# Attention's two layer norms from one set of statistics, with the rows scaled and shifted on ScalarE

## The chip, the cores and the metric

The kernel runs on one core of a Trainium2 chip. The metric is the device time of one execution in microseconds, the median of several runs. Durations inside the kernel come from one profiled execution.

## The reference

Three sublayers work on 2048 rows of 128 numbers, in fp32. `_layernorm` has no weights; the attention block norms its own input again, with weights.

```
x = x + 0.5 * ffn(layernorm(x))           # mixture of 7 experts, top 1, and a shared expert
x = x + block(layernorm(x), ...)          # z = layernorm(x) is the block's input
x = x + 0.5 * ffn(layernorm(x))           # the same weights again

block(z):
  h  = layernorm(z) * norm1_w + norm1_b
  Q, K, V = projections of h to 16 heads of 8, rotary on Q and K
  attn = softmax(Q K^T / sqrt(8), causal, window of 125) V
  z  = z + (attn wo^T) * ls1
  h2 = layernorm(z) * norm2_w + norm2_b
  return z + (gelu(h2 w1^T + b1) w2^T + b2) * ls2
```

In both norms the variance has eps = 1e-5 added ahead of the root. If x has mean m and variance v, then z = (x - m) / sqrt(v + eps) has mean 0 and variance v / (v + eps), so that layernorm(z) = (x - m) / sqrt(v (1 + eps) + eps^2). Both norms can thus be had from m and v.

## The kernel before, in words

Four stages follow one another: `moe` (first FFN), `attention`, `ffn` (the block's own FFN) and `moe` again. A tile is 128 rows (16 tiles, `NT`), a chunk is four tiles (`CH`, four chunks). The change lies in `attention` alone.

The attention stage handles 64 units (`NK`), four per query tile, each of four of the 16 heads. For a unit k TensorE computes `scores(k)`, on which VectorE takes row maxima (`scores` on VectorE, L1084); GpSimd splits a tile's maxima into three bf16 parts (`max_split`, L933 to L936); TensorE turns them (`max_turn`, L1161), ScalarE evicts them (L965), SyncE puts them into rows of the q stack (`max_rows`). Eight units later TensorE lays down the masks (`mask`, L1218) and the transposed scores less the maxima (`turned`, L1238), ScalarE takes their exponential in two instructions (L988), and TensorE multiplies with V one unit later (`values`, L1255). After a tile's four units its output is copied by ScalarE (`drain`, L977) and goes through three jobs (`out(t, 0..2)`): a turn back (L1169) that VectorE divides by the sums (L1058, L1061), a turn (L1172) that ScalarE evicts (L971), a product with wo (L1174) that VectorE adds to z (L1066).

`max_turn`, `v`, `out`, `turn`, `proj` and `turn2` all use one PSUM bank, `pM` (`att_jobs` in the trace). They are numbered in the order of the timeline, and TensorE starts a job only when `s_free` says that the job before it has been evicted (`start`).

`attention_timeline()` builds one list of events, each with a time and a priority, and sorts it by these two; events that are equal in both stay in the order of insertion, where `max_turn` of a tile t > 3 comes after `norm` of a tile before it. Every engine walks this one list and executes the events that it has a function for, each in program order on its own queue. A norm has five steps: `norm(c, 0)` combines the first FFN's result into x and takes statistics of x (VectorE), then the power -1/2 (GpSimd, L921); `norm(c, 1)` writes z (L1025), takes statistics of z, and a second power follows; `norm(c, 2)` writes h, which `turn(c)` (L1136) transposes and ScalarE evicts with the norm's weights (L951). `norm(c, 3)` and `norm(c, 4)` are the second norm of the block: statistics of z after attention with a power, and h; `turn2(c)` (L1143) turns it, ScalarE evicts it (L992). The places come from these tables, in units of half a score step:

```
MAX_AT, V_AT = 10.5, 17.0
NORM2_AT = (4.5, 8.5, 12.0)
NORM_AT = ((-3, -2, -1), (-15, -14, -10), (-14, -4, -1), (-14, -2, 0))
```

What comes ahead of `scores(0)` is the early list: chunk 0 is done between the last steps of the shared expert (`pe_up`, `act_silu`, `dve_mult`, `pe_down`), written out by hand; norm and `turn(1)` of chunk 1 follow, behind 56 matmuls that keep TensorE busy (`keep_busy`, L91) while the stacks are loaded by SyncE (L891). In the list around the change the events are, for example: turned 21, norm(0,4), max_turn 6, values 20, out(4,0); and: turned 23, turn2(0), norm(3,1), turned 24, norm(3,2), v 6, drain 5, turned 25, max_turn 7, turn 3, values 24, out(5,0).

## Time and profile before

| | us |
|---|---|
| median of 3 runs | 525.8 (523.48 to 533.06) |
| the profiled execution | 526.61 |
| its span, first to last instruction | 524.8 |
| TensorE matmul busy | 437.4 (83%) |
| VectorE busy | 288.9 (55%) |
| ScalarE busy | 197.0 (38%) |
| GpSimd busy | 165.8 (32%) |
| mean granted TensorE clock | 0.934 of full |

In the rows, PE is TensorE's matmuls, PEld its weight loads, DVE is VectorE, ACT is ScalarE, POOL is GpSimd and SPq the queue of SyncE. A row of the timeline gives the start and the duration in us, the engine, the line of the kernel, the operation, what it writes and reads, and in brackets how long the engine had been idle before it and what ended that. Rows with xN are N instructions in succession, drawn together from the first start to the last end. Instructions of one engine overlap a little, as the end of one lies under the start of the next.

### The profile page before, as it was taken

Reading aid. Unit: us, or ns where it says so; the run is one execution under the profiler, and the core shown is the slowest. Engines: PE = TensorE matmul, PEld = TensorE weight load, DVE = VectorE, ACT = ScalarE, POOL = GpSimd, SP = SyncE. Lnnn points to the kernel's source line nnn. Section 1 sums busy time; section 2 is a strip of 40 time slices with the busy share of each in tenths; the row PEclk is TensorE's granted clock in tenths of the full one; section 3 lists DMA queues with packets and bytes.
Section 4 is the critical chain, followed back from the end, with each engine's and each line's share of the span. In section 5 each row is a group of like instructions: output and inputs, shape, how many; then the busy total and the mean of one; then the engine's idle time right before and its main releaser. Section 6 shows DMA issues by size and latency. Waiting matters only on the chain. (4 is left out here: it accounts for less than half of the span.)

```text
span 524.8 us, 12635 instructions
## 1 busy us (share of the span) xinstructions
PE 437.4 (83%) x4883; PEld 317.1 (60%) x4883; DVE 288.9 (55%) x1141; ACT 197.0 (38%) x440; POOL 165.8 (32%) x222
## 2 busy tenths in 40 slices
PE   0978999998997777876788887869777798999996
PEld 0836699994552235444454555545566356999984
DVE  7442255553794887578666667314444332555535
ACT  1211245543200035444545556555323122445530
POOL 4056023333151461362155101005230470233330
PEclk9979999999997689997899799999896799999999
DMA  9994930002714023022003100000000014000024
GB/s 243 162 360 130 289 84 27 27 26 71 192 26 136 1 64 103 3 74 65 2 4 95 43 5 4 4 2 1 2 0 1 25 53 115 17 21 27 26 63 124
DMA packets 42860, 35.64 MB, mean 68 GB/s; under 512 B 4752, under 2 KB 37392, under 8 KB 42704
## 3 DMA queue, kind: packets, MB, share of 16 engines
q1 hardware_dynamic: 40080, 29.42, 21.8%
q0 software_dynamic: 2432, 5.00, 3.0%
q8 instruction: 39, 0.64, 0.5%
q10 hardware_dynamic: 288, 0.40, 0.3%
q14 instruction: 21, 0.17, 0.1%
HBM read 17.28 MB, written 11.05 MB: 54 GB/s over the span
## 5 line engine op out<-in xcount | busy, mean ns | idle before, releaser
L988 ACT ACTIVATE att_shared_aT<-att_turned 128x512 f32<-128x512 f32 (+1 forms) x128 | 68.0, 585 | 70.0 <-PE att_turned L1238 70.0
L1084 DVE CUSTOM_DVE_ANT_0 att_shared_sg<-att_scores,masks 128x188 bf16<-128x188 f32 (+2 forms) x272 | 78.4, 338 | 13.7 <-PE att_scores L1203 10.9
L617 PE MATMUL m_bank<-m_xsT,m_expert_up 128*128 128x128 f32 x704 | 85.5, 275 | 0.0
L617 PEld LDWEIGHTS m_bank<-m_xsT,m_expert_up 128*128 128x128 f32 x704 | 82.0, 192 | 0.0
L168 POOL DMA_INDIRECT m_results<-expert_results,row_of_slot x44 | 42.2, 958 | 90.3 <-ACT expert_results L377 87.6
L512 DVE TENSOR_TENSOR m_aT<-m_bank,m_sg 128x512 f32<-128x512 f32 x44 | 30.4, 691 | 62.3 <-ACT m_sg L388 62.3
L627 PE MATMUL m_bank<-m_expert_down,m_aT 128*128 128x128 f32 x352 | 46.7, 276 | 1.0 <-DVE m_aT L512 1.0
L1255 PE MATMUL att_out<-att_shared_aT,att_v_ones 128*16 128x128 f32 x992 | 42.0, 288 | 3.4 <-issue 2.7
L627 PEld LDWEIGHTS m_bank<-m_expert_down,m_aT 128*128 128x128 f32 x352 | 42.8, 192 | 1.4 <-DVE m_aT L512 1.4
L325 POOL DMA_INDIRECT m_sorted_rows<-h_rows,m_put_at x32 | 31.2, 974 | 37.6 <-DVE m_put_at L472 28.4
L146 DVE TENSOR_TENSOR m_shared_aT<-m_bank,m_sg 128x512 f32<-128x512 f32 x24 | 16.4, 690 | 43.3 <-ACT m_sg L139 39.2
L358 ACT ACTIVATE m_xsT<-m_bank 128x128 f32<-128x128 f32 x44 | 12.2, 277 | 66.5 <-PE m_bank L606 65.4
L120 PE MATMUL m_bank<-moe_hT,Wg_s 128*128 128x512 f32 x48 | 30.6, 726 | 6.9 <-DVE m_shared_aT L146 6.9
L139 ACT ACTIVATE m_sg<-m_bank 128x512 f32<-128x512 f32 x24 | 14.3, 597 | 56.1 <-PE m_bank L121 56.1
L1203 PE MATMUL att_scores<-att_k_stack,att_q_stack 64*64 64x188 bf16 (+2 forms) x512 | 23.5, 259 | 5.9 <-DVE att_mx L1084 5.9
L921 POOL TENSOR_TENSOR att_rstd<-att_mv,consts 128x4 f32<-128x4 f32 x11 | 11.2, 1015 | 54.6 <-DVE att_mv L1040 54.6
L1255 PEld LDWEIGHTS att_out<-att_shared_aT,att_v_ones 128*16 128x16 f32 x992 | 22.5, 99 | 9.3 <-issue 3.7
L121 PE MATMUL m_bank<-moe_hT,Wu_s 128*128 128x512 f32 x48 | 28.2, 672 | 0.0
L370 ACT ACTIVATE m_expert_down<-Wd 128x512 f32 x44 | 27.4, 623 | 0.1
L388 ACT ACTIVATE m_sg<-m_bank 128x512 f32<-128x512 f32 x44 | 25.9, 590 | 3.4 <-PE m_bank L617 3.4
L492 DVE COPY m_expert_up<-Wu 128x512 f32 x44 | 26.4, 600 | 0.0
L131 PEld LDWEIGHTS m_bank<-Wd_s,m_shared_aT 128*128 128x128 f32 x192 | 22.2, 192 | 6.4 <-issue 4.2
(169 smaller groups left out, 741.7 us busy)
## 6 DMA issues: line engine op xcount, KB each, us to landing
att_k_stack<-att_split SPq DMA_DIRECT2D x24, 128.0 KB, 2.4
att_q_stack<-att_split SPq DMA_DIRECT2D x24, 128.0 KB, 2.5
m_sorted_rows<-m_xs SPq DMA_DIRECT2D x2, 1419.0 KB, 16.8
m_xs<-m_sorted_rows SPq DMA_DIRECT2D x4, 516.0 KB, 5.4
m_results<-zeros SPq DMA_DIRECT2D x2, 1024.0 KB, 8.8
z_rows<-m_results SPq DMA_DIRECT2D x8, 256.0 KB, 3.8
Wg<-L_ffn_Wg SPq DMA_DIRECT2D x1, 1792.0 KB, 20.3
Wu<-L_ffn_Wu SPq DMA_DIRECT2D x1, 1792.0 KB, 17.7
```

The costliest lines, as they stand in the source:

```text
L120: pe.matmul(self.pG[k % 2], self.W.Wgs[:, P * j:P * j + P], self.hT[:, self.rows(c)], start=True, stop=True)
L121: pe.matmul(self.pU[k % 2], self.W.Wus[:, P * j:P * j + P], self.hT[:, self.rows(c)], start=True, stop=True).then_inc(self.up_done, 1)
L168: pool.indirect_dma_start(C.y_dram[tag], bass.IndirectOffsetOnAxis(C.row_of[:, i:i + 1], 0), C.ys[:, i % 4, :], None).then_inc(C.y_stored[ ...
L325: pool.indirect_dma_start(C.hs_dram[tag], bass.IndirectOffsetOnAxis(put_at[:, t:t + 1], 0), C.h_numbered[:, t, :], None).then_inc(s_scat, 16)
L370: act.activation(wdn[:, i % 2, :], W.Wd[:, bass.ds(expert[i] * HID, HID)], ACT.Copy).then_inc(e_wdn, 1)
L492: dve.tensor_copy(wup[:, i % 2, k, :], w[:, bass.ds(expert[i] * HID, HID)]).then_inc(e_wup, 1)
L512: dve.tensor_tensor(aT[:, i % 2, :, :], pU[i % 2][:, :].rearrange("p (c r) -> p c r", r=P), sg[:, i % 2, :].rearrange("p (c r) -> p c r", ...
L617: last = pe.matmul(bank_of[i % 2][:, P * c:P * c + P], wup[:, i % 2, k, P * c:P * c + P], xsT[:, i % 2, :], start=True, stop=True)
L627: last = pe.matmul(pY[i % 2][:, 0:P], aT[:, i % 2, c, :], wdn[:, i % 2, P * c:P * c + P], start=c == 0, stop=c == HC - 1)
L988: act.activation(dst, src, ACT.Exp).then_inc(s_exp, 1)
L1084: last = dve.tensor_tensor_reduce(junk[rows, n % 4, keys], pS[bank % 3][rows, i, keys], band[rows, keys], 1.0, -3e38, ALU.add, ALU.max, mx ...
L1255: last = pe.matmul(pO[32 * g:32 * g + 2 * HD, P * b:P * b + P], va[:, (t - s) % 3, 4 * b + g, :], pt[:, (2 * k + r) % 4, i, s, :], start=s ...
```

## The change

The statistics of z are no longer taken. `norm(c, 0)` computes two variances from those of x, v + eps and v (1 + eps) + eps^2, and minus the mean; GpSimd raises both to -1/2 in one instruction of 8 elements per row (before, 4) and multiplies them with minus the mean. With these scales and shifts z and h are each written straight from x, four instructions per chunk, on ScalarE with `activation(Identity, scale, bias)`. h comes first (step 1), z second (step 2). Only h of chunk 0 stays on VectorE, and its `dve_mult(4)` now stands ahead of it. h of the second norm (step 4) is on ScalarE too, from a scale and a shift that GpSimd makes from new statistics as before. VectorE waits for z (`s_z`) ahead of the residual add of each chunk's first tile. One number in `NORM_AT` goes from -14 to -13.

```diff
--- before.py
+++ after.py
@@ -684,7 +684,7 @@
 NORM2_AT = (4.5, 8.5, 12.0)
 
 
-NORM_AT = ((-3, -2, -1), (-15, -14, -10), (-14, -4, -1), (-14, -2, 0))
+NORM_AT = ((-3, -2, -1), (-15, -13, -10), (-14, -4, -1), (-14, -2, 0))
 TURN_AT = (0, -4, 1.0, 2.5)
 PROJ_AT = ((6, 7, 14, 15), (-1, 1.5, 9, 10), (6, 7, 14, 14), (6, 7, 14, 15))
 SPLIT_AT = ((9.2, 16.4, 0), (4.7, 12.2, 2), (9.2, 17.2, 0), (9.2, 17.2, 0))
@@ -776,6 +776,12 @@
         stats = sb("stats", [P, NT, 6])
         mv = sb("mv", [P, NT, 2])
         rstd = sb("rstd", [P, NT])
+        shift = sb("shift", [P, NT])
+        minus_mean = sb("minus_mean", [P, NT])
+        both_var = sb("both_variances", [P, NCH, 2, CH])
+        both_rstd = sb("both_rstds", [P, NCH, 2, CH])
+        both_shift = sb("both_shifts", [P, NCH, 2, CH])
+        minus_half = sb("minus_half", [P, 2 * CH])
         h, hT = C.h, C.hT
         paired = sb("paired_weights", [D, 4, D])
         part = sb("rope", [P, 2, 2, 512])
@@ -801,8 +807,9 @@
         s_p = sem("pool_chain")
         s_var = sem("var_ready")
         s_rstd = sem("rstd_ready")
+        s_h0 = sem("first_h_ready")
         s_h = sem("h_ready")
-        s_hT = sem("hT_ready")
+        s_z = sem("z_ready")
         s_fill = [sem(f"stack_rows_filled{k}") for k in range(2)]
         s_va = sem("v_ones_set")
         s_comb = sem("combined")
@@ -914,12 +921,20 @@
             norms = [0]
 
             def norm(c, s):
-                if s in (2, 4):
+                if s in (1, 2, 4):
                     return
                 norms[0] += 1
+                tiles = slice(CH * c, CH * c + CH)
                 pool.wait_ge(s_var, norms[0])
-                pool.tensor_tensor(rstd[:, CH * c:CH * c + CH], mv[:, CH * c:CH * c + CH, 1],
-                                   C.c[:, Consts.HALF:Consts.HALF + CH], ALU.pow).then_inc(s_rstd, 1)
+                if s == 0:
+                    ch.link(pool.tensor_tensor(both_rstd[:, c, :, :], both_var[:, c, :, :],
+                                               minus_half[:, :].rearrange("p (k t) -> p k t", k=2), ALU.pow))
+                    pool.tensor_tensor(both_shift[:, c, :, :], both_rstd[:, c, :, :],
+                                       minus_mean[:, tiles].unsqueeze(1).to_broadcast([P, 2, CH]), ALU.mult
+                                       ).then_inc(s_rstd, 1)
+                else:
+                    ch.link(pool.tensor_tensor(rstd[:, tiles], mv[:, tiles, 1], minus_half[:, 0:CH], ALU.pow))
+                    pool.tensor_tensor(shift[:, tiles], rstd[:, tiles], minus_mean[:, tiles], ALU.mult).then_inc(s_rstd, 1)
 
             def do_split(c, which, i):
                 if (c, which) != (0, 1):
@@ -935,6 +950,7 @@
                 ch.link(pool.tensor_copy(p2, rest))
                 pool.tensor_tensor(p3, rest, p2, ALU.subtract).then_inc(s_ms, 1)
 
+            ch.link(pool.memset(minus_half[:, :], -0.5))
             for i in range(NS - LEFT, NS):
                 scatter_result(pool, C, "m1", i)
             pool.wait_ge(C.s_w2, 16 * C.N_W2)
@@ -950,6 +966,25 @@
                 act.wait_ge(s_full, job[("turn", c)] + 1)
                 act.activation(hT[:, 512 * c:512 * c + 512], pM[:, :], ACT.Identity,
                                scale=W.n1w[:, 0:1], bias=W.n1b[:, 0:1]).then_inc(s_free, 1)
+
+            norm_nth = {}
+            for e in timeline:
+                if e[0] == "norm" and e[2] in (0, 3):
+                    norm_nth[e[1], e[2]] = len(norm_nth) + 1
+
+            def norm(c, s):
+                if s in (0, 3) or (c, s) == (0, 1):
+                    return
+                act.wait_ge(s_rstd, norm_nth[c, 3 if s == 4 else 0])
+                for t in range(CH * c, CH * c + CH):
+                    if s == 4:
+                        src, dst, scale, bias = z, h, rstd[:, t:t + 1], shift[:, t:t + 1]
+                    else:
+                        k, n = 2 - s, t - CH * c
+                        src, dst = x_sb, z if s == 2 else h
+                        scale, bias = both_rstd[:, c, k, n:n + 1], both_shift[:, c, k, n:n + 1]
+                    last = act.activation(dst[:, t, :], src[:, t, :], ACT.Identity, scale=scale, bias=bias)
+                last.then_inc(s_z if s == 2 else s_h, 1)
 
             def v(t):
                 act.wait_ge(s_full, job[("v", t)] + 1)
@@ -996,10 +1031,11 @@
                 shared.act_silu(act, k)
             turn(0)
             shared.act_silu(act, shared.steps - 1)
-            walk(early[early.index(("turn", 0)) + 1:], {"turn": turn})
+            norm(0, 2)
+            walk(early[early.index(("turn", 0)) + 1:], {"turn": turn, "norm": norm})
             act.wait_ge(s_va, 1)
             walk(main, {"turn": turn, "v": v, "max_turn": max_turn, "out": out, "turned": turned,
-                        "turn2": turn2, "drain": drain})
+                        "turn2": turn2, "drain": drain, "norm": norm})
 
         @block.vector
         def _(dve):
@@ -1019,15 +1055,13 @@
                                                  ALU.mult, ALU.add).then_inc(s_comb, 1)
                     dve.wait_ge(s_comb, hi)
                 if s in (1, 2, 4):
-                    dve.wait_ge(s_rstd, norms[0])
-                    for t in range(lo, hi):
-                        src, dst = (x_sb[:, t, :], z[:, t, :]) if s == 1 else (z[:, t, :], h[:, t, :])
-                        last = dve.tensor_scalar(dst, src, mv[:, t, 0:1], rstd[:, t:t + 1],
-                                                 ALU.subtract, ALU.mult)
-                    if s != 1:
-                        last.then_inc(s_h, 1)
-                        return
-                    ch.link(last)
+                    if c == 0 and s == 1:
+                        dve.wait_ge(s_rstd, norms[0])
+                        for t in range(lo, hi):
+                            last = dve.tensor_scalar(h[:, t, :], x_sb[:, t, :], mv[:, t, 0:1], both_rstd[:, 0, 1, t:t + 1],
+                                                     ALU.subtract, ALU.mult)
+                        last.then_inc(s_h0, 1)
+                    return
                 if s == 3:
                     dve.wait_ge(s_free, job[("out", c * CH + CH - 1, 2)] + 1)
                 src = x_sb if s == 0 else z
@@ -1037,7 +1071,13 @@
                 for t in range(lo, hi):
                     last = dve.bn_aggr(mv[:, t, :], stats[:, t, :])
                 ch.link(last)
-                dve.tensor_scalar(mv[:, lo:hi, 1], mv[:, lo:hi, 1], EPS, None, ALU.add).then_inc(s_var, 1)
+                dve.tensor_scalar(minus_mean[:, lo:hi], mv[:, lo:hi, 0], -1.0, None, ALU.mult)
+                if s == 0:
+                    dve.tensor_scalar(both_var[:, c, 0, :], mv[:, lo:hi, 1], EPS, None, ALU.add)
+                    dve.tensor_scalar(both_var[:, c, 1, :], mv[:, lo:hi, 1], 1.0 + EPS, EPS * EPS,
+                                      ALU.mult, ALU.add).then_inc(s_var, 1)
+                else:
+                    dve.tensor_scalar(mv[:, lo:hi, 1], mv[:, lo:hi, 1], EPS, None, ALU.add).then_inc(s_var, 1)
                 norms[0] += 1
 
             def proj(c, s):
@@ -1063,6 +1103,8 @@
                                       ).then_inc(s_free, 1)
                 if s == 2:
                     dve.wait_ge(s_full, job[("out", t, 2)] + 1)
+                    if t % CH == 0:
+                        dve.wait_ge(s_z, t // CH + 1)
                     dve.tensor_tensor(z[:, t, :], pM[:, 0:P], z[:, t, :], ALU.add).then_inc(s_free, 1)
 
             def scores(k):
@@ -1097,10 +1139,9 @@
             for k in range(4):
                 shared.dve_mult(dve, k)
             norm(0, 0)
+            shared.dve_mult(dve, 4)
             norm(0, 1)
-            shared.dve_mult(dve, 4)
             shared.dve_add(dve, 0)
-            norm(0, 2)
             shared.dve_mult(dve, 5)
             shared.dve_mult(dve, 6)
             shared.dve_mult(dve, 7)
@@ -1118,7 +1159,7 @@
 
             nth_norm = {}
             for e in timeline:
-                if e[0] == "norm" and e[2] in (2, 4):
+                if e[0] == "norm" and e[2] in (1, 4) and e[1:] != (0, 1):
                     nth_norm[e[1], e[2]] = len(nth_norm) + 1
 
             def start(e):
@@ -1131,7 +1172,10 @@
 
             def turn(c):
                 start(("turn", c))
-                pe.wait_ge(s_h, nth_norm[c, 2])
+                if c == 0:
+                    pe.wait_ge(s_h0, 1)
+                else:
+                    pe.wait_ge(s_h, nth_norm[c, 1])
                 for j in range(CH):
                     last = pe.transpose(pM[:, P * j:P * j + P], h[:, CH * c + j, :], ident)
                 last.then_inc(s_full, 1)
```

## Rows read from the trace of the kernel before

**Rows 1.** The page's busy time of each engine, with share of the span.
```profile
PE 437.4 (83%) x4883; PEld 317.1 (60%) x4883; DVE 288.9 (55%) x1141; ACT 197.0 (38%) x440; POOL 165.8 (32%) x222
```

**Rows 2.** Waits, 167 to 335 us: who for whom, total us, times, longest.
```profile
ACT att_shared_aT L988 <- PE att_turned L1238: 65.4, 45, 3.1
...
PE att_scores L1203 <- DVE att_mx L1084: 5.9, 7, 1.4
```

**Rows 3.** Timeline of TensorE: gaps behind VectorE's norm blocks.
```profile
193.78 0.53 PE L1203 MATMUL att_scores<-att_k_stack,att_q_stack 64*64 64x188 bf16 x8 [1.37 <-DVE att_mx L1084]
...
205.78 0.36 PE L1203 MATMUL att_scores<-att_k_stack,att_q_stack 64*64 64x188 bf16 x8 [0.80 <-DVE att_mx L1084]
...
238.66 0.48 PE L1172 MATMUL att_jobs<-consts,att_shared_aT 128*128 128x128 f32 x1 [3.72 <-DVE att_shared_aT L1061]
```

**Rows 4.** Timeline around norm(3,1) and norm(3,2), TensorE and ScalarE.
```profile
254.87 0.24 PE L1201 MATMUL att_scores<-att_k_stack,att_q_stack 64*64 64x124 bf16 x4 [1.29 <-DVE att_mx L1084]
...
256.44 0.22 PE L1161 MATMUL att_jobs<-identb,att_mx_parts 128*48 128x128 bf16 x1 [1.03 <-POOL att_mx_parts L936]
257.02 0.83 PE L1136 MATMUL att_jobs<-consts,h_rows 128*128 128x128 f32 x4 [0.36 <-ACT att_mx_rows L965]
...
252.49 1.08 ACT L988 ACTIVATE att_shared_aT<-att_turned 128x512 f32<-128x512 f32 x2
```

**Rows 5.** Timeline around norm(0,4) and max_turn(6), TensorE and ScalarE.
```profile
245.98 0.22 PE L1161 MATMUL att_jobs<-identb,att_mx_parts 128*48 128x128 bf16 x1 [0.81 <-POOL att_mx_parts L936]
...
246.69 0.66 PE L1169 MATMUL att_jobs<-consts,att_shared_sg 128*128 128x128 f32 x4
...
245.33 1.08 ACT L988 ACTIVATE att_shared_aT<-att_turned 128x512 f32<-128x512 f32 x2
...
246.30 0.26 ACT L965 ACTIVATE att_mx_rows<-att_jobs 48x128 bf16<-48x128 bf16 x1
```

**Rows 6.** Timeline of TensorE at the turn of chunk 2.
```profile
207.75 0.66 PE L1136 MATMUL att_jobs<-consts,h_rows 128*128 128x128 f32 x4 [0.47 <-ACT att_v_ones L958]
```

**Rows 7.** Stretches: length, busy us (instructions) by engine, clock, DMA share, GB/s.
```profile
292.00:298.00 6.00, 5.63 (x94) 3.63 (x94) 3.21 (x19) 2.45 (x5) 0.20 (x1) 0.50 0.01 2
...
300.00:324.00 24.00, 19.31 (x526) 13.22 (x529) 15.62 (x102) 14.77 (x35) 1.66 (x8) 1.00 0.02 5
324.00:330.00 6.00, 4.53 (x139) 3.13 (x129) 5.59 (x35) 3.46 (x9) 1.79 (x5) 1.00 0.01 4
```

**Rows 8.** Groups by line and shape: busy us, mean ns, idle before.
```profile
L988 ACT ACTIVATE att_shared_aT<-att_turned 128x512 f32<-128x512 f32 x120 | 65.3, 599 | 64.4 <-PE att_turned L1238 64.4
...
L921 POOL TENSOR_TENSOR att_rstd<-att_mv,consts 128x4 f32<-128x4 f32 x11 | 11.2, 1015 | 54.6 <-DVE att_mv L1040 54.6
...
L971 ACT ACTIVATE att_shared_aT<-att_jobs 128x128 f32<-128x128 f32 x16 | 4.5, 284 | 5.6 <-PE att_jobs L1172 5.6
...
L934 POOL TENSOR_TENSOR att_mx_rest<-att_mx,att_mx_parts 128x16 f32<-128x16 f32 x16 | 3.5, 218 | 1.3
...
L951 ACT ACTIVATE moe_hT<-att_jobs,n1b_col,n1w_col 128x512 f32<-128x512 f32 x4 | 3.1, 776 | 22.5 <-PE att_jobs L1136 22.5
...
L1371 ACT ACTIVATE moe_hT<-ffn_bank 128x512 f32<-128x512 f32 x3 | 1.8, 597 | 14.6 <-PE ffn_bank L1394 14.6
```

**Rows 9.** Chunk 1 ahead of the first scores; last, a group of transfers to landing.
```profile
157.76 1.02 POOL L921 TENSOR_TENSOR att_rstd<-att_mv,consts 128x4 f32<-128x4 f32 x1 [4.53 <-DVE att_mv L1040]
158.38 3.86 SPq L891 DMA_DIRECT2D att_q_stack<-att_split  x6
...
162.58 1.11 DVE L1025 TENSOR_SCALAR h_rows<-z_rows,att_mv,att_rstd 128x128 f32<-128x128 f32 x4 [1.13 <-POOL att_rstd L921]
...
163.84 0.63 PE L1136 MATMUL att_jobs<-consts,h_rows 128*128 128x128 f32 x4 [1.67 <-DVE h_rows L1025]
...
167.34 0.43 PE L1203 MATMUL att_scores<-att_k_stack,att_q_stack 64*64 64x64 bf16 x8
...
att_q_stack<-att_split SPq DMA_DIRECT2D x24, 128.0 KB, 2.5
```

## Prediction

> **What bounds the kernel now.** I read the page's busy shares first: TensorE is busy for 83% of the span, VectorE for 55%, ScalarE for 38% [rows 1]. The change touches only the attention stage, from about 131 to 345 us. Next I read who waited for whom while scores are computed, 167 to 335 us. ScalarE's exponentials wait 65.4 us for TensorE; TensorE's scores wait 5.9 us for VectorE, in 7 places [rows 2]. So TensorE has the long list, and what counts is each gap in front of one of its instructions. Going through the timeline I find three kinds. VectorE is inside a norm block when row maxima or a reciprocal are due: 1.37 us at 193.78, 0.80 at 205.78, 3.72 at 238.66 [rows 3], 1.29 at 254.87 [rows 4]. The maxima's split on GpSimd is late, as it stands behind a power or a late VectorE: 1.03 us at 256.44 [rows 4], 0.81 at 245.98 [rows 5]. Or ScalarE still holds the job bank `pM`: 0.47 us at 207.75 [rows 6]. A gap can cost twice: from 292 to 298 us, after a row of gaps, the granted clock is at its lower level (0.50, 1.2 GHz), from 300 to 324 us at its upper one [rows 7].
>
> **What one operation costs.** Four of the norm's 128x128 `tensor_scalar` take 1.11 us on VectorE [rows 9]. The trace has no ScalarE instruction of 128x128 with a scale and a bias from SBUF, so I bound it. A plain copy of 128x128 takes 284 ns, one of 128x512 takes 597 ns, and the 128x512 one with scale and bias columns 776 ns [rows 8], 179 ns or 1.3 times more. If the 179 ns belong to the instruction, the small one takes 463 ns; if they grow with the elements, 369 ns; at the least 284 ns. Two exponentials of 599 ns [rows 8] stand as 1.08 us together [rows 5], so neighbours overlap by 0.12 us. Four in a row, a block, take 4 x 0.463 - 3 x 0.12 = 1.5 us; the ends are 0.8 us and, with some 26 ns more for an SBUF source, 1.6 us. I take 1.5 us, as two columns to be fetched are the same work at any width.
>
> The Trainium skill (ScalarE: Activation LUTs, "What ACT_TABLE_LOAD costs") gives 186 ns plus 0.833 ns per element, 93 ns more for each column operand, and an overlap of 93 ns. By it a block is an estimated 1.64 us and the sum below would be some 0.6 us higher. For the 776 ns row [rows 8] it says 799 ns, so the trace agrees within 3%.
>
> On GpSimd the power of 4 elements takes 1.015 us, against 0.22 us for a small difference [rows 8]. Its 8-element form lies between 1.0 us (all fixed) and 0.22 + 2 x 0.79 = 1.8 us (all in the elements). I take 1.8 us, since only the slower end can matter. The new product adds about 0.3 us with its wait. On VectorE each new 4-element instruction adds 0.1 to 0.17 us.
>
> **Part by part.**
> - *Chunk 0.* VectorE loses four `tensor_scalar` and a set of statistics, but it waits there for `dve_mult(4)`, whose input comes from TensorE. The order mult, add, h becomes mult, h, add, of the same length, and `pe_up(7)` still waits for the mult behind them. A later GpSimd result has some 1.5 us of cover. z of chunk 0 runs on an idle ScalarE. 0 us.
> - *Chunk 1, the start of the scores.* Before, the first power starts at 157.76, then come z, new statistics and a second power; h runs from 162.58, the turn starts at 163.84 and the first scores, behind a projection at the low clock, at 167.34 [rows 9]. The six q-stack transfers are issued from 158.38 to 162.24, and one lands in 2.5 us [rows 9]: 164.7 us is the floor. After: power 158.0 to 159.8, product to 160.1, h on ScalarE to 161.6, z there to 163.1. The turn follows the busy matmuls that end at 162.2 and is done at 162.8; its eviction starts at 163.1 behind z and ends at 163.9; the projection, the clock still high, ends about 164.8; scores from 165.2. Gain 2.1 us (ends 1 and 2.6). The next units are bound by VectorE, so the gain stays.
> - *norm(2,0), before 193.78.* Two more small instructions on VectorE ahead of awaited maxima: +0.2 us. The longer power and the product hold back two split pieces and the maxima's split by up to 1.3 us, of which 0.9 us is slack: +0.3 us. Together +0.5 us (0.2 to 0.8).
> - *norm(2,1) and norm(2,2), 202 to 208 us.* VectorE loses some 2.5 and 1.1 us, and the 0.80 us gap goes. But on ScalarE the h block stands behind turned(6), which costs turned(7) 0.2 us, and the z block behind turned(7): it ends near 206.8, two exponentials follow, and the v eviction ends at 208.2 instead of 207.7. The turn of chunk 2, at 207.75 now, waits for just that [rows 6]. A ScalarE gap takes the place of the VectorE one: +0.5 us (-0.4 to 0.7).
> - *norm(3,0), before 238.66.* The same two instructions ahead of the 3.72 us gap [rows 3]: +0.2 us.
> - *norm(c,4), three times (about 246, 291 and 328 us).* The timeline has norm(0,4) at 58.5 and `max_turn` of tile 6 at 58.5 as well, the norm first. So on ScalarE the block comes behind the exponentials of turned(21) and ahead of the eviction of the turned maxima. That eviction starts at 246.30 now, right behind the exponentials, and TensorE's next job at 246.69 needs the bank that it frees [rows 5]: slack 0.1 us. With the block between, it ends at 246.3+1.5+0.3 = 248.1. That is +1.4 us, and GpSimd's 0.3 us is hidden below it. VectorE's saved 1.1 us buys nothing there, since its next work waits for that same job. The two other places have the same order and slack. 3 x 1.4 = +4.2 us (3 x 0.7 to 3 x 1.5).
> - *norm(3,1) and norm(3,2), 252 to 258 us.* VectorE loses 3.6 us, and with it the gaps of 1.29 and 1.03 us [rows 4]. ScalarE's order becomes: turn2(0) evicted at 252.5, h block 254.0, two exponentials (they start at 252.49 now [rows 4]) 255.0, z block 256.5, v 256.7, drain 257.2, two exponentials 258.2, maxima 258.5. The turn of chunk 3 starts behind that; now it starts at 257.02 [rows 4]: +1.5 us (0 to 1.8).
> - *Waits and order.* `z_ready` stands ahead of the residual add of each chunk's first tile, on VectorE, with scores queued behind it; z of chunk 2 is done near 207 us and first asked for near 295. SyncE's queue is not moved. The changed number in `NORM_AT` (-14 to -13) passes no other event. 0 us.
>
> Sum without the clock: -2.1+0.5+0.5+0.2+4.2+1.5 = +4.8 us.
>
> **The clock.** From 292 to 298 us 94 matmuls took 5.63 us at 0.50; at 1.00 the mean is 19.31/526 = 37 ns, which makes 3.45 us for 94. So six us at the low level cost 2.2 us [rows 7]. From 324 to 330 us, with gaps much like those at 245 us, the clock stayed at 1.00 [rows 7]. The change puts 1.4 us more idle time right into that stretch and into the one at 246 us, and lengthens the gap at 208 us. I take one more full low stretch, or two short ones: +2.2 us (0 to 6.6). Total +7.0 us on the profiled execution's 526.6 us: 533.6 us. That execution lies 0.8 us above the median of 525.8 us, so the forecast is 532.8 us, with 526 to 539 as its own range (all low ends give 0, all high ones 13).
>
> **Rivals.**
> - *ScalarE's idle time takes the blocks* (not slower). It is idle for 65.4/45 = 1.5 us ahead of a pair of exponentials [rows 2] and 38% busy [rows 1]. Then the start gains 2.1 us, the gaps of 0.80, 1.29 and 1.03 us go, and a short low-clock stretch of some 1.2 us with them: 525.8-6.4 = 519.4 us. Against it: the rows at 246.30 and 246.69 leave no idle time at that place [rows 5]. It decides where the block adds under 0.3 us to that eviction. Chance 0.15.
> - *Small blocks, steady clock.* A block is 0.8 to 1.1 us and no further stretch goes low: start -2.1, maxima 2.1 to 3, chunk 3 0.3, others 0.5, in sum 1 to 2: about 527 us. Chance 0.15.
> - *Every new gap drops the clock.* Three further full stretches, 6.6 us on the 4.8: 537 us, up to 540. For it: behind the gaps of 1.29 and 1.03 us four transposes take 0.83 us against 0.66 at 207.75 [rows 4, 6], so these were enough. Chance 0.15.
> - *The forecast*, 529 to 536 us: 0.55.
>
> The Trainium skill (Perfetto Trace Analysis, "Optimizing Scalar/DVE Operations") says that when VectorE is saturated, moving work to ScalarE may make sense. The first rival is what that rule gives here; the trace has VectorE at 55% of the span [rows 1], saturated only inside the norm blocks.
>
> A measurement of this kernel can tell about 2% (10.5 us) from no change. Below 515.3 us is only a fringe of the first rival, 0.02; above 536.3 us most of the third and a little of the forecast, 0.15; within, 0.83. The range for 8 in 10 is 522 to 538 us: it leaves out the lower half of the first and the top of the third.
>
> **What the changed profile would show.** Right: ScalarE blocks of 1.5 us; the first scores near 165 us; the maxima's eviction a block later behind turned(21), (37) and (53), with TensorE idle ahead of the turn of the heads' output; no long gap named VectorE at turned(25), but more idle time around it in all; more stretches with a clock under 1.00. Wrong: blocks near 0.8 us; maxima evicted before the block; first scores still at 167 us, so that the q stack and not the turn held them; or a lower clock over the first units, which eats the start's gain. The clock is what would most make me wrong, as I place it only by likeness.

## The result and the profile after

| | before | after |
|---|---|---|
| median, us | 525.7 (4 runs, 523.5 to 533.1) | 539.2 (4 runs, 538.6 to 543.3) |
| the profiled execution; its span | 526.6; 524.8 | 538.95; 537.0 |
| mean granted TensorE clock in it | 0.934 | 0.920 |

The change makes the kernel slower, by a ratio of 1.028 [1.0241, 1.0318], or 13.5 us. I had forecast +7.0 us, to 532.8, with 538 as the upper end; 539.2 lies above it. A second measurement gave 537.9 us and 1.0213 [1.0147, 1.0279]. Ratios, here and below, leave disturbed executions out (of e4 four in ten), so they aren't always the quotient of two medians.

The page of after, its first part and the slices of the clock:

```profile
PE 444.7 (83%) x4883; PEld 323.9 (60%) x4883; DVE 273.8 (51%) x1076; ACT 211.9 (39%) x480; POOL 166.6 (31%) x226
...
PEclk9979999999998769999799699798877799999999
```

The work has moved as the change says: VectorE lost 15.1 us and ScalarE took 14.9 us [rows 1]. Neither has become a bound. TensorE executes the same 4883 matmuls and is busy for 7.3 us longer with them; that alone says that part of the loss is clock.

Groups of after by line and shape (busy us, mean ns of one, idle before), the answer to [rows 8]:

```profile
L986 ACT ACTIVATE z_rows<-x_rows,att_both_shifts,att_both_rstds 128x128 f32<-128x128 f32 x16 | 6.6, 484 | 0.0
...
L986 ACT ACTIVATE h_rows<-z_rows,att_shift,att_rstd 128x128 f32<-128x128 f32 x12 | 4.9, 488 | 0.0
...
L930 POOL TENSOR_TENSOR att_both_rstds<-att_both_variances,att_minus_half 128x8 f32<-128x8 f32 x4 | 6.6, 1656 | 18.1 <-DVE att_both_variances L1077 18.1
...
L932 POOL TENSOR_TENSOR att_both_shifts<-att_both_rstds,att_minus_mean 128x8 f32<-128x8 f32 x4 | 0.8, 204 | 0.3
```

Waits of after from 167 to 345 us (total us, times, longest), the answer to [rows 2]:

```profile
PE att_scores L1247 <- DVE att_mx L1126: 8.0, 7, 2.5
...
PE att_jobs L1213 <- ACT att_mx_rows L1000: 6.1, 11, 0.9
...
PE att_turned L1262 <- ACT att_shared_aT L1023: 3.1, 8, 1.3
...
PE att_jobs L1205 <- ACT att_v_ones L993: 1.5, 1, 1.5
```

The last three are TensorE waiting for ScalarE. The same view of before has 3.7 and 1.7 us for the first two of them and no row for the third. I set each TensorE instruction of after against the same one of before and followed the difference of their starts:

| from the same point of before | after is later by, us |
|---|---|
| attention begins | -0.3 |
| first scores, 164.5 us | -2.8 |
| first maxima turned, 181.7 us | -2.6 |
| first masks, 186.2 us | -1.2 |
| past norm(2,0), 192.7 us | -1.1 |
| past chunk 2's turn | +0.2 |
| ahead of, past norm(0,4) | -0.1, +1.3 |
| past norm(3,1), norm(3,2) | +3.0 |
| past norm(1,4) | +5.3 |
| past norm(2,4), end of attention | +9.0 |
| end of the block's own FFN | +11.8 |
| end | +12.2 |

*The start.* The timeline of after from 157 to 165 us, the answer to [rows 9]:

```profile
157.60 1.65 POOL L930 TENSOR_TENSOR att_both_rstds<-att_both_variances,att_minus_half 128x8 f32<-128x8 f32 x1 [4.66 <-DVE att_both_variances L1077]
...
159.56 1.65 ACT L986 ACTIVATE h_rows<-x_rows,att_both_shifts,att_both_rstds 128x128 f32<-128x128 f32 x4 [14.62 <-POOL att_both_shifts L932]
...
161.71 0.60 PE L1180 MATMUL att_jobs<-consts,h_rows 128*128 128x128 f32 x4
...
163.47 1.12 PE L1194 MATMUL att_jobs<-moe_hT,att_paired_weights 128*128 128x512 f32 x2 [1.16 <-ACT moe_hT L967]
...
164.52 0.31 PE L1247 MATMUL att_scores<-att_k_stack,att_q_stack 64*64 64x64 bf16 x8
```

One power and a ScalarE block take the place of two powers and two VectorE blocks, and the scores begin at 164.52 instead of 167.34. Most of it is there until 181.7 us. Then TensorE's next three busy matmuls, first in after and then in before:

```profile
181.88 1.45 PE L91 MATMUL att_turned<-masks,identb 128*128 128x512 bf16 x3
```

```profile
184.51 0.82 PE L91 MATMUL att_turned<-masks,identb 128*128 128x512 bf16 x3
```

A low stretch lies here in after and not in before, and 1.4 us of the start's gain goes in 4 us.

*norm(2,0) and chunk 2.* The gap ahead of the scores behind norm(2,0), in after:

```profile
192.67 0.53 PE L1247 MATMUL att_scores<-att_k_stack,att_q_stack 64*64 64x188 bf16 x8 [2.31 <-DVE att_mx L1126]
...
207.97 0.66 PE L1180 MATMUL att_jobs<-consts,h_rows 128*128 128x128 f32 x4 [1.27 <-ACT att_v_ones L993]
```

2.31 us where it was 1.37 [rows 3], but before has 0.96 us more ahead of the maxima of that tile, two units earlier, which after has not: the gaps are level, and the starts move by 0.1 us. The second row is the turn of chunk 2: 1.27 us behind ScalarE for what was 0.47 us behind ScalarE and 0.80 us behind VectorE [rows 3, 6]. The gaps are level again, and yet after loses 1.3 us here; the stretches further down say where.

In the second profile of after both losses lie elsewhere. It is still 3.4 us ahead of before at 200 us (0.8 us of that from before the attention stage), and 2.0 us of it go between there and the turn of chunk 2. Which microseconds the low clock takes differs between executions of one kernel.

*norm(0,4).* ScalarE and TensorE of after, 245 to 249 us, the answer to [rows 5]:

```profile
245.21 1.09 ACT L1023 ACTIVATE att_shared_aT<-att_turned 128x512 f32<-128x512 f32 x2
246.18 1.64 ACT L986 ACTIVATE h_rows<-z_rows,att_shift,att_rstd 128x128 f32<-128x128 f32 x4
247.72 0.26 ACT L1000 ACTIVATE att_mx_rows<-att_jobs 48x128 bf16<-48x128 bf16 x1
...
246.33 0.22 PE L1205 MATMUL att_jobs<-identb,att_mx_parts 128*48 128x128 bf16 x1 [1.28 <-POOL att_mx_parts L951]
...
248.04 0.66 PE L1213 MATMUL att_jobs<-consts,att_shared_sg 128*128 128x128 f32 x4 [0.93 <-ACT att_mx_rows L1000]
```

The maxima are turned by 246.55 and could be evicted at once, but ScalarE is inside the block until 247.8, and TensorE's next job needs that bank. The two matmul groups were 0.71 us apart in before and are 1.71 us apart now. The other 0.47 us of the 1.46 is the longer wait ahead of the first of them, for GpSimd (1.28 against 0.81 us [rows 5]), whose split now stands behind the new product. It would cost nothing by itself, since the block ends later still.

*Chunk 3* (ScalarE's h block, TensorE behind the exponentials that it delays, and the maxima behind the v eviction that the z block delays), the answer to [rows 4]:

```profile
253.74 1.64 ACT L986 ACTIVATE h_rows<-x_rows,att_both_shifts,att_both_rstds 128x128 f32<-128x128 f32 x4
...
256.24 1.64 ACT L986 ACTIVATE z_rows<-x_rows,att_both_shifts,att_both_rstds 128x128 f32<-128x128 f32 x4
...
255.91 0.35 PE L1262 MATMUL att_turned<-masks,identb 64*64 64x376 bf16 x4 [1.28 <-ACT att_shared_aT L1023]
...
258.09 0.30 PE L1205 MATMUL att_jobs<-identb,att_mx_parts 128*48 128x128 bf16 x1 [1.48 <-ACT att_v_ones L993]
```

The gaps of 1.29 us behind VectorE and 1.03 us behind GpSimd [rows 4] have gone, and ScalarE's of 1.28 and 1.48 us stand in their place, with the turn behind them.

*norm(1,4)*, TensorE of after, 293 to 297 us. The block is the same as at norm(0,4); something else is new:

```profile
293.77 0.22 PE L1205 MATMUL att_jobs<-identb,att_mx_parts 128*48 128x128 bf16 x1 [1.39 <-POOL att_mx_parts L951]
...
295.37 1.12 PE L1213 MATMUL att_jobs<-consts,att_shared_sg 128*128 128x128 f32 x4 [0.82 <-ACT att_mx_rows L1000]
296.42 0.53 PE L1262 MATMUL att_turned<-masks,identb 64*64 64x376 bf16 x4
```

Behind the two gaps the four transposes take 1.12 us instead of 0.66, and four masks 0.53 instead of 0.35: this is the clock's lower level. Stretches of after and then of before: norm(2,0) to chunk 2's turn, norm(1,4)'s chunk, norm(2,4)'s chunk, and the third chunk of the block's own FFN (length, busy us and instructions of PE, PEld, DVE, ACT, POOL, then granted clock). They are cut at nearly the same work: the first of after holds 0.2 us more of the turn, its last 1 us more of idle time. The row 335 to 341 us has no partner; it is the low part of norm(2,4)'s chunk.

```profile
186.20:208.20 22.00, 17.02 (x334) 10.62 (x334) 14.64 (x96) 12.56 (x33) 6.92 (x17) 0.77 0.33 92
...
272.20:306.10 33.90, 27.20 (x575) 17.34 (x567) 19.19 (x120) 18.36 (x42) 14.17 (x23) 0.85 0.20 54
306.10:344.30 38.20, 30.45 (x740) 20.36 (x732) 22.13 (x142) 23.05 (x54) 4.47 (x18) 0.91 0.02 4
...
335.00:341.00 6.00, 5.63 (x95) 3.65 (x95) 2.95 (x18) 1.97 (x5) 0.00 (x0) 0.54 0.02 5
393.00:407.00 14.00, 11.23 (x72) 10.81 (x72) 5.29 (x18) 0.82 (x2) 1.89 (x2) 0.76 0.00 0
```

```profile
187.40:207.70 20.30, 15.08 (x332) 9.52 (x331) 17.05 (x108) 9.75 (x25) 8.47 (x18) 0.83 0.39 107
...
269.20:300.70 31.50, 25.95 (x577) 16.61 (x566) 20.21 (x122) 16.62 (x38) 14.00 (x22) 0.89 0.22 58
300.70:335.30 34.60, 27.71 (x747) 18.87 (x732) 23.08 (x145) 21.51 (x50) 4.27 (x17) 1.00 0.02 5
...
385.00:395.00 10.00, 8.46 (x72) 8.03 (x72) 4.31 (x17) 0.60 (x1) 1.02 (x1) 1.00 0.00 0
```

The first stretch shows the 1.3 us: with nearly equal gaps its matmuls are busy 1.9 us longer (1.7 without that part of the turn), at 0.77 for 0.83. norm(2,4)'s had a clock of 1.00 and has 0.91, and is 3.6 us longer: 1.4 us for the block and 2.2 us for the clock. The FFN's code is the same in both kernels and its wait as well. Its turn in after and in before:

```profile
394.52 1.11 PE L1438 MATMUL ffn_bank<-consts,h_rows 128*128 128x128 f32 x4 [3.14 <-DVE h_rows L665]
```

```profile
385.54 0.66 PE L1394 MATMUL ffn_bank<-consts,h_rows 128*128 128x128 f32 x4 [3.14 <-DVE h_rows L665]
```

The same 3.14 us of idle time is followed by a low clock in one and not in the other, and this stage, in which nothing was changed, is 2.8 us longer. The same turn in the second profile of after, in e4 and in e5 (two of the experiments below, which lose nothing at an equal clock):

```profile
393.39 1.12 PE L1438 MATMUL ffn_bank<-consts,h_rows 128*128 128x128 f32 x4 [3.14 <-DVE h_rows L665]
```

```profile
384.61 1.11 PE L1438 MATMUL ffn_bank<-consts,h_rows 128*128 128x128 f32 x4 [3.14 <-DVE h_rows L665]
```

```profile
379.89 1.12 PE L1435 MATMUL ffn_bank<-consts,h_rows 128*128 128x128 f32 x4 [3.14 <-DVE h_rows L665]
```

So this low stretch comes back in after, but kernels without the loss have it too.

### The profile page after: what moved, and what is told of

Its sections match the earlier page's. It is cut to its first block and busy times, and to the rows that moved or that the text cites. A ratio compares the mean times of both kernels' runs of the same rounds, so it can differ in the third digit from the quotient of the medians.

```text
span 537.0 us, 12619 instructions
## 1 busy us (share of the span) xinstructions
PE 444.7 (83%) x4883; PEld 323.9 (60%) x4883; DVE 273.8 (51%) x1076; ACT 211.9 (39%) x480; POOL 166.6 (31%) x226
## 5 line engine op out<-in xcount | busy, mean ns | idle before, releaser
L617 PE MATMUL m_bank<-m_xsT,m_expert_up 128*128 128x128 f32 x704 | 87.1, 278 | 0.0
L617 PEld LDWEIGHTS m_bank<-m_xsT,m_expert_up 128*128 128x128 f32 x704 | 83.6, 195 | 0.0
L1299 PE MATMUL att_out<-att_shared_aT,att_v_ones 128*16 128x128 f32 x992 | 43.5, 296 | 3.2 <-issue 2.4
L358 ACT ACTIVATE m_xsT<-m_bank 128x128 f32<-128x128 f32 x44 | 12.2, 278 | 67.4 <-PE m_bank L606 64.9
L948 POOL CAST att_mx_parts<-att_mx 128x16 bf16<-128x16 f32 x16 | 3.2, 198 | 79.1 <-DVE att_mx L1126 79.1
L1262 PE MATMUL att_turned<-masks,identb 64*64 64x376 bf16 (+1 forms) x256 | 24.6, 375 | 3.4 <-ACT att_shared_aT L1023 3.3
```

Of the source, the lines that this page charges most:

```text
L617: last = pe.matmul(bank_of[i % 2][:, P * c:P * c + P], wup[:, i % 2, k, P * c:P * c + P], xsT[:, i % 2, :], start=True, stop=True)
L1299: last = pe.matmul(pO[32 * g:32 * g + 2 * HD, P * b:P * b + P], va[:, (t - s) % 3, 4 * b + g, :], pt[:, (2 * k + r) % 4, i, s, :], start=s ...
```

## The experiments

Theory A is the prediction's: ScalarE blocks of some 1.6 us stand in the queue ahead of evictions that TensorE needs, and the idle time that they make lowers the clock as well. Theory B, the rival: what was added on VectorE and GpSimd (a power of 8 elements, a product, two or three small instructions) holds up the maxima. The kernels ran in three groups, each beside runs of before; the medians of before were 525.0, 525.5 and 525.6 us. Edits are against after where nothing else is said.

| kernel | median us (runs) | ratio to before | clock, median | at equal clock |
|---|---|---|---|---|
| after, again | 537.9 (4) | 1.0213 [1.0147, 1.0279] | 0.920 | +5.8 |
| e1, maxima first | 528.6 (10) | 1.0065 [1.0026, 1.0103] | 0.936 | +2.3 |
| e2, norm(c,4) on VectorE | 528.9 (10) | 1.0064 [1.0023, 1.0105] | 0.938 | +2.4 |
| e3, chunks placed | 528.7 (10) | 1.0059 [1.0022, 1.0097] | 0.938 | +2.6 |
| e4, all placed | 527.8 (10) | 0.9971 [0.9920, 1.0021] | 0.932 | -0.3 |
| e5, all rows on VectorE | 522.7 (10) | 0.9945 [0.9914, 0.9977] | 0.948 | -0.4 |
| e7, gaps filled | 532.0 (10) | 1.0086 [1.0043, 1.0129] | 0.938 | +5.4 |
| e8, FFN filled | 532.1 (4) | 1.0143 [1.0061, 1.0225] | 0.934 | +4.8 |
| e11, no columns | 527.8 (10) | 1.0042 [1.0001, 1.0082] | 0.940 | +1.6 |
| e9, placed and filled | 521.4 (10) | 0.9915 [0.9874, 0.9956] | 0.952 | -1.2 |
| e10, VectorE and filled | 517.5 (4) | 0.9841 [0.9759, 0.9922] | 0.959 | -1.5 |
| e6, before, filled | 522.9 (10) | 0.9944 [0.9905, 0.9983] | 0.943 | -1.4 |

The last column needs a word, as the conclusions lean on it. Each execution comes with its mean granted clock, and within one kernel time follows clock: 75 executions of before, from 522.6 us at a clock of 0.950 to 533.1 us at 0.923, have a correlation of -0.95. One straight line with the same slope for all kernels, fitted to the 177 executions of the three groups, gives 3.45 us per 0.01 of clock and leaves a scatter of 0.8 us. The column is each kernel's distance from before on these lines, in us, with an uncertainty of 0.6 us for 10 runs and 0.9 us for 4. So the time can be told in two parts: what the work's order costs, and what the clock costs. It is a way of counting, not an experiment, and good to about 1 us: with 14 of the slower executions left out, the slope is 3.1 us per 0.01, and after stands 7.1 us above before, e7 5.2, e1 2.6 and e4 0.7 below it. With its eight executions after stands some 6 us above before at equal clock, and its 0.021 lower clock costs 0.021/0.01 x 3.45 = 7.2 us. A sum over places in the one pair of profiles gives 3.2 and 9.0 us instead (below), where the line would give the clock of that pair (0.934 and 0.920) only 4.6 us, and the matmuls are busy for 7.3 us longer. A low microsecond costs less where TensorE would wait anyway: at 165 to 172 us the clock of before is low and that of after isn't, but the next wait for VectorE is 1.16 us in before and 2.55 us in after. The clock's share of the loss is thus about half, and known to no better than 2 us or so.

**e1, the maxima first.** The change keeps everything and lets `max_turn` go ahead of norm(c,4).

```diff
-NORM2_AT = (4.5, 8.5, 12.0)
+NORM2_AT = (4.5, 8.6, 12.0)
```

> The changed kernel with norm(c,4) at 8.6 in place of 8.5, so that ScalarE evicts the turned maxima first and writes the four rows of h after. Nothing is taken away. Theory A (ScalarE's blocks stand ahead of evictions that TensorE needs): the three delays of 1.4 us behind turned(21), (37) and (53) go, -4.3 us, and the longer low-clock stretches behind the second and third may go too, -3 us: 531 to 535 us against 539.2. Theory B (the longer power and product on GpSimd and the new small instructions on VectorE are the cost): no change, 538 to 540. Theory C (the clock alone, hit by chance): anything, with the gap ahead of the turn of the heads' output gone all the same.

It gave 528.6 us. ScalarE and TensorE of e1 at norm(0,4):

```profile
244.91 0.22 PE L1205 MATMUL att_jobs<-identb,att_mx_parts 128*48 128x128 bf16 x1 [1.38 <-POOL att_mx_parts L951]
...
245.17 0.27 ACT L1000 ACTIVATE att_mx_rows<-att_jobs 48x128 bf16<-48x128 bf16 x1 [0.38 <-PE att_jobs L1205]
245.34 1.64 ACT L986 ACTIVATE h_rows<-z_rows,att_shift,att_rstd 128x128 f32<-128x128 f32 x4
...
245.62 0.66 PE L1213 MATMUL att_jobs<-consts,att_shared_sg 128*128 128x128 f32 x4
```

The block has its full 1.64 us and TensorE's next job has no idle time before it. One tenth in one table brings 9 us, some 3.5 of it at equal clock (4.2 in the prediction's sum) and the rest as clock. The time is below the 531 us that I had as the lower end, as more came back from the clock than I had allowed. The wait for GpSimd is still there, 1.38 us for 0.81 [rows 5], and now bare: with the block gone from in front, B has its term, 0.3 to 0.6 us at each of the three places, which is about what is missing from the 4.2.

**e2, norm(c,4) back on VectorE**, with its power and product on GpSimd as in after. The first part of the edit is ScalarE's `norm`, the second VectorE's; TensorE's waits follow (cut).

```diff
-                if s in (0, 3) or (c, s) == (0, 1):
+                if s in (0, 3, 4) or (c, s) == (0, 1):
                     return
...
+                    if s == 4:
+                        dve.wait_ge(s_rstd, norms[0])
+                        for t in range(lo, hi):
+                            last = dve.tensor_scalar(h[:, t, :], z[:, t, :], mv[:, t, 0:1], rstd[:, t:t + 1],
+                                                     ALU.subtract, ALU.mult)
+                        last.then_inc(s_h0, 1)
...
```

> The changed kernel with h of the second norm, norm(c,4), written on VectorE as before the change; GpSimd still makes its scale and shift. Theory A: the same as with the maxima first, 531 to 535 us, because VectorE's 1.1 us lies where it waits for TensorE. Theory B: no change, 538 to 540 us.

It gave 528.9 us, within 0.3 us of e1 and again below the range expected. Taking the block off ScalarE and putting it behind the eviction are worth the same, so what costs is its place in the queue, not the work.

**e3, chunks 2 and 3 placed.** z goes from ahead of the turn to a place behind it (-1 and 0 become 5), where nobody waits for it, and chunk 3's h one half step earlier.

```diff
-NORM_AT = (..., (-14, -4, -1), (-14, -2, 0))
+NORM_AT = (..., (-14, -4, 5), (-14, -3, 5))
```

> The changed kernel with h of chunk 3 one place earlier (-3) and z of chunks 2 and 3 behind out(t,1) of a later tile (5), where ScalarE waits 1.3 us for TensorE anyway. Theory A: the 1.6 us lost between turned(22) and turned(26) and some 0.2 us at chunk 2 go, and with the gaps the low clock behind 258 us: 535.5 to 537.5 us. Theory B: no change, 538 to 540 us.

It gave 528.7 us, 3.4 us under after at equal clock and 9 us in all. The prediction had +0.5 and +1.5 us for these two places, and only those could come back as waits. I had expected 535.5 us at the least: this is the widest miss of the experiments. The most of it is clock; the 1.4 us beyond the forecast at equal clock are little more than the uncertainty.

**e4, both edits.** e1's and e3's together.

> Both moves together: maxima first, and chunks 2 and 3 placed in ScalarE's waits. Theory A: the two gains add up, -6 us and -3 to -6 us of clock, 527 to 533 us, and if nothing else is against the change it comes near 523 us, the kernel before less the start's 2.1 us. Theory B: 538 to 540 us.

The ratio is 0.9971 [0.9920, 1.0021], no difference to before, but its ten executions lie in two groups, four from 520.9 to 524.2 us and six from 527.6 to 529.7 us, and the median of all ten is 2.8 us above before at a clock of 0.932 for 0.941. What is equal to before is the time at equal clock. The profiled execution, of the upper group, shows both halves: at its low turn above it is 0.9 us ahead of before (384.61 for 385.54 us), and it loses 2.8 us in the chunk behind. e4 has each addition that B blames. The groups of e4:

```profile
L930 POOL TENSOR_TENSOR att_both_rstds<-att_both_variances,att_minus_half 128x8 f32<-128x8 f32 x4 | 6.6, 1655 | 18.1 <-DVE att_both_variances L1077 18.1
L986 ACT ACTIVATE z_rows<-x_rows,att_both_shifts,att_both_rstds 128x128 f32<-128x128 f32 x16 | 6.5, 485 | 0.0
```

So B isn't the cause: the same instructions of the same length cost 6 us at equal clock in one order and nothing in another. What is left for B is the small term seen in e1. That it is what eats the start's gain of 2 us is likely but not shown: in e5 below the waits for GpSimd at norm(c,4) are back at 0.63, 1.06 and 1.04 us, and e5 stands no lower at equal clock. The prediction's first rival, that ScalarE's idle time takes the blocks, is thus true of this order and not of the one that the change has. Its gain of 6.4 us doesn't come even so; at equal clock e4 ends 0.3 us under before.

**after again**, unaltered, beside the next kernels.

> The changed kernel itself once more, unaltered, beside the others: how much of its 13.5 us is there each time. If the clock takes its low stretches by chance, its runs spread over some 8 us and the median may come down to 533; if they belong to this order of work, it stays near 539 us.

537.9 us: the result repeats within 1.3 us.

**e5, all rows on VectorE.** The joint statistics stay, ScalarE gets nothing (`s != 9` lets no step through) and the shifts go. The second part of the edit is VectorE's; GpSimd's and TensorE's parts are cut.

```diff
-                if s in (0, 3) or (c, s) == (0, 1):
+                if s != 9:
                     return
...
                 if s in (1, 2, 4):
...
+                    dve.wait_ge(s_rstd, norms[0])
+                    for t in range(lo, hi):
+                        if s == 4:
+                            src, dst, scale = z, h, rstd[:, t:t + 1]
+                        else:
+                            k, n = 2 - s, t - lo
+                            src, dst, scale = x_sb, z if s == 2 else h, both_rstd[:, c, k, n:n + 1]
+                        last = dve.tensor_scalar(dst[:, t, :], src[:, t, :], mv[:, t, 0:1], scale,
+                                                 ALU.subtract, ALU.mult)
...
```

> One set of statistics for both norms, as in the change, but every row scaled on VectorE; no shift and no minus-mean, one less small instruction each. Theory A (ScalarE's blocks are the cost): gains the start's 2 us and some 1.5 us of VectorE's time between 202 and 257 us against the kernel before, 520 to 524 us. Theory B (the longer power and the small instructions are the cost): 530 us or more. A third one, that the 8-element power delays the maxima of tile 2, gives 0.5 to 1 us more than A.

522.7 us, 0.5% under before, as expected; at equal clock it is level, within the uncertainty. The statistics' half of the change is a small gain at most; the ScalarE half, in the order of the change, turns it into a loss.

**e7, the gaps filled.** TensorE's waits at norm(c,4) get five matmuls of 128x512 into a free bank ahead of `max_turn` and five ahead of `out(t, 0)`. The waits stay; TensorE isn't idle in them.

```diff
             def max_turn(t):
+                if t in (6, 10, 14):
+                    pe.wait_ge(s_exp, 2 * (4 * t - 3))
+                    keep_busy(pe, C, flat_bank(pT[(2 * (4 * t - 3) + 2) % 3]), 5)
...
             def out(t, s):
+                if s == 0 and t in (4, 8, 12):
+                    keep_busy(pe, C, flat_bank(pT[(2 * (4 * t + 5) + 2) % 3]), 5)
```

> The changed kernel with five matmuls without use (128x512, 1.07 us at the full clock) put into TensorE's two gaps behind each norm(c,3), ahead of max_turn and ahead of out(t,0), for tiles 6, 10, 14 and 4, 8, 12. The gaps of 1.3 and 0.9 us stay as long, only not idle. Clock theory (a gap of idle time is what costs twice): the low stretches from 294 and 335 us go, 3.2 us, perhaps the one at 394 us as well: 533 to 536 us against 539.2. If the gaps cost their own length alone: no change or 1 us more.

532.0 us, 6 us less than after and 1 us below the range expected. The stretches of e7 around norm(1,4) and norm(2,4):

```profile
290.00:302.00 12.00, 10.46 (x237) 6.49 (x228) 7.53 (x51) 8.17 (x19) 2.39 (x8) 1.00 0.26 69
330.00:342.00 12.00, 10.31 (x212) 6.42 (x213) 3.84 (x26) 8.21 (x20) 1.41 (x7) 1.00 0.02 4
```

Clock 1.00 where after had 0.69 and 0.73 over the same stretches. At equal clock e7 is where after is (+5.4 against +6): the evictions are as late as ever, and what came back is the clock, to within the uncertainty of 1 us or so.

**e8, the FFN filled.** The block's own FFN, unchanged by the change, gets the same in its waits for h: 13, 13 and 4 matmuls ahead of its turns.

```diff
             def turn(n):
-                pe.wait_ge(s_h, CH * n + CH)
                 if n >= 2:
                     pe.wait_ge(s_hT, n - 1)
+                if n >= 1:
+                    keep_busy(pe, C, pT[n % 2][:, :], 4 if n == NCH - 1 else 13)
+                pe.wait_ge(s_h, CH * n + CH)
```

> The changed kernel with matmuls without use in the feed-forward stage, where TensorE waits 3.1 us for the rows of the next chunk (13, 13 and 4 of them). Clock theory: the low stretches that begin at 382 and 394 us in the changed kernel go, 1 and 3.5 us: 534 to 537 us. Otherwise no change.

532.1 us; over the stretch of its third chunk, where after had 0.76:

```profile
391.00:402.00 11.00, 9.53 (x79) 8.49 (x78) 4.29 (x20) 1.19 (x2) 1.02 (x1) 1.00 0.00 0
```

This takes 6 us from after (expected 2 to 5) without touching the changed stage, but only 1.0 of them at equal clock. So the FFN's low stretches can be had back by filling. It doesn't show that the change made them.

**e11, the blocks shorter.** ScalarE's rows as plain copies; the scale and shift are left out of z and of h (chunk 0's h excepted), so its time alone means something.

```diff
-                    last = act.activation(dst[:, t, :], src[:, t, :], ACT.Identity, scale=scale, bias=bias)
+                    last = act.activation(dst[:, t, :], src[:, t, :], ACT.Copy)
```

> The changed kernel with ScalarE's rows copied plainly: scale and shift are left out of z and h (chunk 0's h excepted), so the output is another one, but each instruction loses its two column operands. A block of four should take some 0.9 us in place of 1.64. Theory A (the blocks' length is what TensorE waits for, at some 5 places): 0.7 us less each, 3.5 us, and more than that from the clock: 528 to 533 us against 538.8. If the order alone mattered and not the length: no change.

527.8 us, at the lower end of what I expected. The first fence shows its group of z, the second its timeline at norm(0,4):

```profile
L986 ACT ACTIVATE z_rows<-x_rows 128x128 f32<-128x128 f32 x16 | 3.6, 302 | 0.0
```

```profile
244.80 0.91 ACT L986 ACTIVATE h_rows<-z_rows 128x128 f32<-128x128 f32 x4
```

At equal clock, blocks of 0.91 us in the same places cost 1.6 us where blocks of 1.64 us cost 6. The loss goes with the length of the block in front of the eviction. It is also what the lower bound of 0.8 us would have meant.

**e9, e10 and e6, placed or on VectorE, and filled.** e9 is e4 with the fills ahead of `max_turn` and in the FFN, e10 is e5 with them, e6 is before with them.

> The changed kernel with maxima first, chunks 2 and 3 placed, and matmuls without use ahead of max_turn (three tiles) and in the feed-forward stage's waits. Clock theory: against the placed version (527.8 us, clock 0.932) the clock rises to 0.945 or more: 520 to 523 us. If filling does not help beside the placing: 526 to 528.

> One set of statistics, all rows scaled on VectorE, with the same filling. Clock theory: 522.7 us less 2 to 4: 518 to 521 us, the fastest of all.

> The kernel before with the same filling and nothing of the change: what the filling alone is worth. Clock theory: it has 62 us of low clock, of which some 5 to 10 lie behind these gaps: 521 to 524 us. With it the gain of one set of statistics can be told apart from that of the filling.

e9 and e6 came within their ranges. e10 is the fastest, 517.5 us or 1.6% under before (4 executions). The joint statistics alone (e5) and the fills alone (e6) are worth 0.6% each. With ScalarE doing the rows in the better order (e9) it is 0.9%: even then the move has nothing over leaving the rows on VectorE. Taken together, e1, e2, e3, e7, e8 and e10 all ended below their ranges, mostly as the clock gave back more than I had allowed for.

## Why the prediction was right in direction and half in size

- **What bounds the kernel.** Right: time follows TensorE's gaps. ScalarE's work is 14.9 us more and the time moves by 13.5, but e4 does the same work for nothing at equal clock.
- **The cost of a block.** Forecast 1.5 us, measured 1.64 us; the upper end of 1.6 was the true one. The guess that two columns are the same work at any width held (484 less 302 is 182 ns, against 179 at 512 elements [rows 8]), and an SBUF source costs 18 ns more (302 against 284 ns) [rows 8]. The Trainium skill (ScalarE: Activation LUTs, "What ACT_TABLE_LOAD costs") gave an estimated 1.64 us for the block, and the trace agrees.
- **Power and product.** Forecast 1.8 and 0.3 us, measured 1.66 and 0.2.
- **The start.** Forecast -2.1, measured -2.3 us up to 181.7 us. The order came as written: turn behind the busy matmuls, eviction behind z, scores at 164.5 for 165.2. The clause that missed is "so the gain stays": in this profile a low stretch at 182 to 186 us takes 1.4 us of it, and in the second one the clock takes its part ahead of chunk 2's turn.
- **norm(2,0), norm(2,1), norm(2,2).** Forecast +1.0. In gaps it was about +0.1; at chunk 2 ScalarE's gap took VectorE's place exactly. Another 1.3 us came by the clock.
- **norm(3,0).** Forecast +0.2; the gap of 3.72 us became 3.86, and from chunk 2's turn to norm(0,4) after gains 0.3 us in all.
- **norm(0,4).** Forecast +1.4, measured +1.46. The slack of 0.1 us read off two rows [rows 5] was the heart of the case, and e1, e2 and e11 show it from three sides. GpSimd's delay is hidden below the block, as written, but it is real, and bare once the block has gone. norm(1,4) and norm(2,4) repeat it: +2.35 and +3.65 us, the rest over 1.4 being clock.
- **norm(3,1) and norm(3,2).** Forecast +1.5, measured +1.6.
- **Chunk 0, waits, order.** Forecast 0, and so it was: the -0.3 us of the table is there when attention begins, and no row of after has TensorE waiting for z.
- **The sum without the clock.** Forecast +4.8. By place: -0.3 -2.3 +0.1 +0 -0.3 +1.4 +1.6 +1.5 +1.5 = +3.2 us; at equal clock +6. The forecast lies between.
- **The clock: the step that failed.** The term of the sum that was mis-sized is the clock's. I took "one more full low stretch, or two short ones", +2.2 us. It was 7.2 us by the medians' clocks. By place in the profile: 1.4 at 182 us, 1.3 at chunk 2, 0.9 at norm(1,4), 2.2 at norm(2,4), 2.8 in the FFN, 0.4 in the last stage, in sum 9.0. The price of a low microsecond was right: 3.45 us per 0.01 of clock, or 0.33 us for each us at the lower level (0.01 of the mean is 2 x 0.01 x 525 = 10.5 us there), against 2.2/6 = 0.37 from [rows 7]. Their number was wrong: 6 us forecast, and 2 x (0.080 x 537 - 0.059 x 524) = 24 us by the medians' clocks.
- **The rivals.** "Every new gap drops the clock", 537 to 540 us at 0.15, was nearest to what happened: it has three further full stretches, and after has the low stretch at norm(1,4) grown, a new one at norm(2,4) and one in the FFN, but none behind norm(0,4). Its name is not borne out in full, as the FFN's is behind no new gap. It deserved more than 0.15: the trace had shown four transposes at 0.83 us behind gaps of 1.29 and 1.03 us [rows 4], in the region where the change put new gaps, and I weighed against it one stretch that stayed at 1.00 [rows 7]. I also looked for the clock's cost only inside the changed stage.
- **The other side.** The Trainium skill (Perfetto Trace Analysis, "Optimizing Scalar/DVE Operations") says that moving work to ScalarE may make sense when VectorE is saturated. Here VectorE had 55% [rows 1], so its condition wasn't met, and the relief bought nothing: e5 leaves the rows there and is faster than e4 by the medians and level at equal clock.

What is left open is which idle microsecond lowers the clock. That after's clock is lower is sure from eight executions (0.912 to 0.932, against 0.923 to 0.951 of before), and that e7 and e8 raise it too. The FFN's low stretch is hardly chance alone, as both profiles of after have it, and it isn't made by ScalarE's blocks alone, as e5 has none of them and has it, and e3 has them and doesn't at this turn (0.66 us for the transposes). What decides it is not shown, and so 2.8 of the 9.0 us above can't be laid at the door of a particular new gap.

## What to carry to other kernels

On an engine with an in-order queue ask what stands right behind the moved work, not how busy the engine is: a 1.6 us block ahead of an eviction with 0.1 us of slack cost 1.4 us, and one place further back it was free. Where the list is sorted by a time, equal times are decided by order of insertion, and a tenth put there is an experiment worth running first. Idle time of TensorE was paid twice here, the second time at the clock, and the second payment was about as large as the first. So each new gap deserves a term of its own for the clock, and not one for all; matmuls into a free bank during a known wait took that second part away (e7).

## What the runs showed of the hardware

- An `activation` of 128x128 with scale and bias columns takes 484 ns, a plain copy from SBUF 302 ns; four in a row take 1.64 and 0.91 us.
- GpSimd's power takes 1.02 us for 4 elements per row and 1.66 us for 8, so 0.16 us per element and 0.37 us besides: nearer to all in the elements than to all fixed.
- A low clock after equal idle time is not certain: behind 3.14 us of idle the four transposes took 0.66 us in one execution and 1.11 us in the other.
- Filling waits with matmuls that compute nothing wanted shortened before by 0.6% (e6) and after by 6 us (e7, e8), with no work removed.
